# The incidence turned by transfers in place of TensorE from group 3 on, and the inverses taken between the steps of the variance

**Profiler page.** One profiled execution on the slowest core, in us unless ns is written; L12 is line 12 of the kernel. 1 busy time (PEld: TensorE's weight loads), 2 busy tenths in 40 slices (PEclk: granted clock), 3 DMA queues, 4 the chain that ended last, 5 costly groups with the idle time before them and its releaser, 6 DMA issues. The chain is left out here.

```text
span 539.1 us, 14048 instructions
## 1 busy us (share of the span) xinstructions
PE 526.5 (98%) x4126; PEld 491.5 (91%) x4126; DVE 441.6 (82%) x1051; ACT 441.2 (82%) x816; POOL 442.6 (82%) x487
## 2 busy tenths in 40 slices
PE   8999999999999999999999999999999999999992
PEld 7799999999999999999999999999999999999982
DVE  4777889878789887888978888988888978878887
ACT  4868898888899888898888888988888988887751
POOL 4688988888888888988889888888988888888553
PEclk9999999999999999999999999999999999999998
DMA  8144344334324334424423434413434423333112
GB/s 249 59 83 116 97 101 117 77 81 114 108 86 117 82 80 111 116 78 117 88 73 112 117 78 117 110 53 110 117 78 117 108 66 99 97 71 89 40 39 79
DMA packets 60777, 51.86 MB, mean 96 GB/s; under 512 B 6484, under 2 KB 56408, under 8 KB 60760
## 3 DMA queue, kind: packets, MB, share of 16 engines
q1 hardware_dynamic: 60760, 51.65, 36.4%
HBM read 34.80 MB, written 16.84 MB: 96 GB/s over the span
## 5 line engine op out<-in xcount | busy, mean ns | idle before, releaser
L1120 PE MATMUL ps_v<-w_hi,h_hi 128*128 128x258 f32 x512 | 134.9, 285 | 1.0 <-DVE w_lo L892 1.0
L1120 PE MATMUL ps_v<-w_lo,h_hi 128*128 128x256 f32 x512 | 132.4, 282 | 0.0
L533 ACT ACTIVATE h_sb<-hid,b_col 128x512 f32<-128x512 f32 x128 | 87.4, 683 | 47.4 <-PE hid L1087 47.3
L424 POOL TENSOR_TENSOR sq_pair<-h_sq 128x512 f32<-128x512 f32 x63 | 97.7, 1570 | 32.6 <-ACT h_sq L546 32.6
L1120 PE MATMUL ps_v<-w_hi,h_lo 128*128 128x258 f32 x512 | 104.9, 287 | 0.2 <-DVE h_lo L754 0.2
L1087 PE MATMUL hid<-u_hi,w_hi 128*128 128x512 f32 x256 | 102.9, 402 | 0.0
L1087 PE MATMUL hid<-u_hi,w_lo 128*128 128x512 f32 x256 | 99.8, 390 | 0.0
L1120 PEld LDWEIGHTS ps_v<-w_hi,h_hi 128*128 128x128 f32 x512 | 97.5, 190 | 1.2 <-DVE w_lo L892 1.2
L1120 PEld LDWEIGHTS ps_v<-w_lo,h_hi 128*128 128x128 f32 x512 | 96.3, 188 | 0.0
L602 ACT ACTIVATE out_sb<-z_sb,z_shift,z_rstd 128x256 f32<-128x256 f32 x120 | 62.5, 590 | 35.8 <-DVE z_shift L819 35.8
L754 DVE TENSOR_TENSOR h_lo<-h_sb,h_hi 128x1024 fp32r<-128x1024 f32 x64 | 86.2, 1347 | 3.6 <-ACT h_hi L541 3.0
(11 more groups left out here) (142 smaller groups left out, 1120.7 us busy)
## 6 DMA issues: line engine op xcount, KB each, us to landing
x_sb<-in_x SPq DMA_DIRECT2D x32, 512.0 KB, 6.1
out<-out_sb SPq DMA_DIRECT2D x30, 512.0 KB, 2.9
adj_sb<-in_adj SPq DMA_DIRECT2D x32, 256.0 KB, 5.9
d_inv_all<-d_inv_rows SPq DMA_DIRECT2D x30, 256.0 KB, 5.2
w_rows<-in_L_gnn_W SPq DMA_DIRECT2D x2, 512.0 KB, 5.6
out<-out_sb SPq DMA_DIRECT2D x3, 256.0 KB, 2.1
d_inv_rows<-d_inv SPq DMA_DIRECT2D x30, 2.0 KB, 1.4
gamma_all<-in_L_gnn_gamma SPq DMA_DIRECT2D x1, 256.0 KB, 7.0
```

What stands on the lines that cost most here:

```text
L424: nc.gpsimd.tensor_tensor(sq_pair[:, i], h_sq[:, 2 * i], h_sq[:, 2 * i + 1], ALU.add).then_inc(pair_ready, 1)
L533: nc.scalar.activation(h_sb[:, hb], ps_hid[hb % 2][:, :], ACT.Relu, bias=b1_col[:, hb:hb + 1]).then_inc(h_ready, 1)
L1120: last = nc.tensor.matmul(ps_v[:, b, 0:n], h[:, hb, nodes_b], w[:, hb, 0:n], start=(piece == 0 and i == 0), stop=(piece == 2 and i == 1))
```

**Old kernel.**

- median of the runs: 541.19 us
- profiled execution, its own time: 540.91 us
- profiled execution, span: 539.1 us
- PE busy: 526.5 us (98%)
- DVE, ACT, POOL busy: 441.6, 441.2, 442.6 us (82% each)
- DMA queue q1: 51.65 MB, 36.4% of 16 engines
- start of `square_incidence` in two iterations that follow each other: 256.71 and 272.80 us

**Task.**

```python
def hypergraph_conv(x, adj, W, b):
    H = (adj != 0).astype(x.dtype)             # incidence, 128 x 128 a graph
    w = adj.reshape(N, -1)[:, :C]              # the first row of adj
    xw = jnp.einsum('ncd,hd->nch', x, W)
    Dn = 1 / jnp.einsum('nce,ne->nc', H, w)    # 0 where the sum is 0
    Be = 1 / H.sum(axis=1)                     # 0 where the sum is 0
    m = Be[:, :, None] * jnp.einsum('nce,nch->neh', H, xw)
    return Dn[:, :, None] * jnp.einsum('nce,neh->nch', H, m) + b

h = layer_norm(relu(hypergraph_conv(x, adj, W1, b1)), gamma, beta)   # 512 wide
y = hypergraph_conv(h, adj, W2, b2) + x                              # 256 wide
out = layernorm(x + y)
```

**Patch.** From group 3 on, the transposes of the incidence leave TensorE and the copy of them leaves ScalarE. SyncE issues four transposing transfers from `inc_bf` to `inc_t_bf`, one per graph, in iteration g for group g+3, behind the spreading of g+2's inverse degrees; what read the transpose waits for the transfers. On VectorE the sums of g+2 are read, made safe and inverted between the four small steps of the variance, ahead of the incidence of g+3 and of the rows of v; `d_inv` follows the incidence and also waits for it and for `s_done`, and so keeps the transfers behind it safe. On GpSimd `edge_columns` goes ahead of the additions of the squares; nothing else moves there. On ScalarE `h_block` of blocks 2 and 3 go ahead of `h_high` of 0 and `v_high` of 1, each in its turn. The sums of products, their sizes and their parts are unchanged.

```diff
             return not (isinstance(k, int) and grp(k, off) < 3)
+        def by_dma(k, off):
+            return not (isinstance(k, int) and grp(k, off) < 3)
+        def wait_inc_t(eng, k, off):
+            if by_dma(k, off):
+                wait(eng, inc_t_in[off % 2], 16 * G4 * (k + off // 2 - (1 - off % 2)))
+            else:
+                wait(eng, inc_t_ready, grp(k, off) + 1)
         def whole(k, off, i):
...
                 wait(sp, d_rows_out, 16 * (g - 1))
                 sp.dma_start(d_inv_all[:, p], d_inv_rows[p].rearrange("i j -> (i j)").partition_broadcast(P)
                              ).then_inc(d_all_in[p], 16)
+            def turn_incidence(k, off):
+                p = off % 2
+                for j in range(G4):
+                    sp.dma_start(inc_t_bf[:, p, j], inc_bf[:, p, j], transpose=True).then_inc(inc_t_in[p], 16)
             def store(k, off):
...
                 g = grp(k, off)
-                if exists(k, off + 4):
+                if first:
+                    load_adj(k, off + 4)
+                    load_adj(k, off + 5)
+                    turn_incidence(k, off + 3)
+                elif exists(k, off + 4) and not (isinstance(k, int) and g == 1):
                     load_adj(k, off + 4)
                 if not (isinstance(k, int) and k == 0):
                     store(k, off - 2)
                 if exists(k, off + 2):
                     spread_d_inv(k, off + 2)
+                    if exists(k, off + 3) and not first:
+                        turn_incidence(k, off + 3)
                     wait(sp, u_done, DB * (g + 1))
                     wait(sp, xb_ready, 2 * (g + 1))
...
                     split_inverses(k, off + 2)
                     weigh_high(k, off + 2)
+                if exists(k, off + 3):
+                    edge_columns(k, off + 3)
                 add_pair(k, off, 0)
                 add_pair(k, off, 1)
                 add_squares(k, off)
                 z_scale(k, off - 1, (0, 1))
-                if exists(k, off + 3):
-                    edge_columns(k, off + 3)
                 if exists(k, off + 2):
                     low_at(k, off + 1)
...
-                if isinstance(k, int) and g == 0:
+                if g == 0:
                     last.then_inc(first_inc_ready, 1)
-                elif isinstance(k, int) and g == 2:
+                elif g == 2:
                     last.then_inc(third_inc_ready, 1)
-                if not in_parts(k, off):
-                    last = nc.scalar.activation(whole(k, off, 0), turned_inc(k, off)[:, 0:256].bitcast(BF16), ACT.Copy)
+                last = nc.scalar.activation(whole(k, off, 0), turned_inc(k, off)[:, 0:256].bitcast(BF16), ACT.Copy)
                 last.then_inc(inc_t_ready, 1)
...
                     u_high(k, off + 1, db)
-                copy_inc_t(k, off + 3)
                 weigh_edges(k, off + 2)
...
                 h_block(k, off, 0)
                 h_block(k, off, 1)
                 v_high(k, off - 1, 0)
+                h_block(k, off, 2)
                 h_high(k, off, 0)
-                h_block(k, off, 2)
+                h_block(k, off, 3)
                 v_high(k, off - 1, 1)
-                h_block(k, off, 3)
                 h_high(k, off, 1)
                 square(k, off, 0)
                 square(k, off, 1)
                 u_high(k, off + 1, 0)
-                if exists(k, off + 3):
-                    copy_inc_t(k, off + 3)
                 u_high(k, off + 1, 1)
                 if exists(k, off + 2):
...
             def incidence(k, off):
                 g, p = grp(k, off), off % 2
                 wait(dve, adj_in[p], loads(k, off))
-                wait(dve, inc_turned, g - 1)
+                if by_dma(k, off - 2):
+                    wait_inc_t(dve, k, off - 2)
+                else:
+                    wait(dve, inc_turned, min(g - 1, 3) if isinstance(k, int) else 3)
                 wait(dve, sums_done, g - 1)
                 nc.vector.tensor_scalar(inc_bf[:, p], adj_sb[:, p], 0.0, None, ALU.not_equal
...
-            def inverses(k, off):
+            def safe_sums(k, off):
                 g = grp(k, off)
                 wait(dve, sums_read, g + 1)
                 nc.vector.tensor_scalar(safe[:, :], sums8, TINY, None, ALU.max).then_inc(sums_safe, 1)
+            def invert(k, off):
+                g = grp(k, off)
                 wait(dve, sums_safe, g + 1)
                 wait(dve, edge_inc_ready, g)
                 wait(dve, edge_high_ready, g - 3)
                 nc.vector.reciprocal(inv[:, :], safe[:, :]).then_inc(inv_ready, 1)
+            def invert_degrees(k, off):
+                g = grp(k, off)
                 wait(dve, inv_ready, g + 1)
+                if exists(k, off + 1) and not (isinstance(k, int) and g < 3):
+                    wait(dve, inc_ready, g + 2)
+                    wait(dve, s_done, g)
                 nc.vector.scalar_tensor_tensor(d_inv[:, off % 2], sums8[:, G4:2 * G4], 0.0, inv[:, G4:2 * G4],
                                                ALU.is_gt, ALU.mult).then_inc(d_inv_ready, 1)
+            def inverses(k, off):
+                safe_sums(k, off)
+                invert(k, off)
+                invert_degrees(k, off)
             def scale_at(k, off):
                 g, p = grp(k, off), off % 2
...
                     last_iteration(k, off)
                     return
+                inverted = exists(k, off + 2)
+                both = (0, 1)
                 sum_squares(k, off - 1)
-                h_means(k, off - 1, (0, 1))
-                h_variances(k, off - 1, (0, 1))
+                h_mean_of(k, off - 1, both)
+                if inverted:
+                    read_sums(k, off + 2)
+                h_mean_square(k, off - 1, both)
+                if inverted:
+                    safe_sums(k, off + 2)
+                h_raw_of(k, off - 1, both)
+                if inverted:
+                    invert(k, off + 2)
+                h_var_of(k, off - 1, both)
                 if exists(k, off + 3):
                     incidence(k, off + 3)
+                if inverted:
+                    invert_degrees(k, off + 2)
                 scale_at(k, off + 1)
                 v_rows(k, off - 1, 0)
-                if exists(k, off + 2):
-                    read_sums(k, off + 2)
                 v_rows(k, off - 1, 1)
-                if exists(k, off + 2):
-                    inverses(k, off + 2)
                 low_v(k, off - 1, 0)
                 h_low(k, off, 0)
...
             def turn_incidence(k, off):
                 g = grp(k, off)
                 wait(pe, inc_ready, g + 1)
-                if isinstance(k, int) and g in (2, 3):
+                if g == 2:
                     pe.wait_ge(at_ready, 2)
-                    wait(pe, inc_t_ready, g)
-                else:
-                    wait(pe, at_ready, g - 1)
                 for j in range(G4):
                     last = nc.tensor.transpose(turned_inc(k, off)[:, j * 64:(j + 1) * 64].bitcast(BF16), inc_bf[:, off % 2, j],
...
                 elif isinstance(k, int) and g == 2:
                     pe.wait_ge(third_inc_ready, 1)
                 else:
-                    wait(pe, inc_t_ready, g + 1)
+                    wait_inc_t(pe, k, off)
                 if isinstance(k, int) and g == 3:
                     pe.wait_ge(t_ready, 1)
...
                 wait(pe, edge_high_ready, g - 2)
                 if isinstance(k, int) and g == 1:
                     pe.wait_ge(u_lo_ready, 2)
-                elif exists(k, off + 1) and not (isinstance(k, int) and g == 0):
-                    wait(pe, inc_t_ready, g + 2)
+                elif isinstance(k, int) and g == 2:
+                    pe.wait_ge(inc_t_ready, 3)
                 for j in range(G4):
...
                 second(k, off, 1)
-                turn_incidence(k, off + 3)
                 second(k, off, 2)
...
                 mix(k, off - 1, 1)
                 make_u(k, off + 1, 0)
                 make_u(k, off + 1, 1)
-                if exists(k, off + 3):
-                    turn_incidence(k, off + 3)
                 second(k, off, 0, (0,))
                 mix(k, off - 1, 2)
```

More of the change, by code:

```diff
@@ L135, in hypergraph_block @@
         d_all_in = [sem(f"d_all_in{p}") for p in range(2)]
+        inc_t_in = [sem(f"inc_t_in{p}") for p in range(2)]
         ones_ready = sem("ones_ready")
@@ L413, in weigh_high @@
                 g, p = grp(k, off), off % 2
-                wait(pool, inc_t_ready, g + 1)
+                wait_inc_t(pool, k, off)
                 wait(pool, s_done, g - 1)
@@ L580, in weigh_edges @@
                 g, p = grp(k, off), off % 2
-                wait(act, inc_t_ready, g + 1)
+                wait_inc_t(act, k, off)
                 wait(act, s_done, g - 1)
@@ L589, in weigh_edges @@
                 else:
+                    act.wait_ge(inc_t_ready, g + 1)
                     wait(act, inv_ready, g + 1)
@@ L760, in sum_squares, with h_mean_of @@
```

(30 more changed lines are left out.)

**After the run.** New time over old: 1.0223, so slower.

The changed kernel takes 553.32 us (median; 553.04 to 553.68) against 541.17 us before: ratio 1.0223, 95% interval 1.0211 to 1.0235. It is 12.15 us slower. The forecast was 533.6 us.

A forecast was written before the change was run, and what follows sets the result against it. The prediction took TensorE as the bound: 0.28 us off each of 29 groups, 8.1 us, less a few tenths for altered waits, so 7.6 us off 541.2 gave 533.6 us, range 531.5 to 541.5 us.

The forecast's parts named there:

- That nothing would take TensorE's place: In the stretch the change touches, whatever leaves TensorE's stream shortens the 16.09 us iteration, if nothing replaces it as last wait.
- a few tenths lost to altered waits elsewhere: Allowance for altered waits outside the hidden transfers; 7.6 us was taken off 541.2.
- That the four transposes would give back 0.28 us in each of 29 groups, 8.1 us: Behind `make_u` on TensorE: transposes 0.20 us plus 0.08 us for the change of kind, 8.1 us in all.
- change of kind: The second layer's first matmul behind the transposes takes 0.20 us to the next instead of 0.12, costing another 0.08 us.
- That the other engines' path has slack: ScalarE's copy is off the path; inverses fill VectorE's pauses and give GpSimd work sooner; nothing counted for either.
- That the transfers would be hidden: Four transposing transfers follow at about 262, `sums` wants them at 273.47 or 0.28 earlier, leaving about 11 us.
- The strongest way to the other side: Transfers one after another from 266.7, 2.1 us each, end 1.9 us late: about 588 us; slower by over 0.2%: chance 0.20.

**Why the prediction was wrong.**

**That nothing would take TensorE's place (wrong, and the main step).** The prediction named TensorE as the bound, saw its stream full, and reckoned that whatever leaves it shortens the iteration, with "a few tenths lost to altered waits elsewhere". It gave no term at all to the move of a copy of 0.19 us on GpSimd, `edge_columns` (`group_w` in the traces), and that move is the main cause of the measured outcome. The copy had stood between `z_rstd` and `at_lo`, just while VectorE issued `z_shift`. Without it `at_lo`, which reads two operands from SBUF, starts 0.07 us ahead of `z_shift`, which also reads two, and `z_shift` ends only with it: 1.22 us in place of 0.16. ScalarE's normalisation and, behind it, the hidden blocks that TensorE's accumulators wait for come late, and so do VectorE's sums, `at_sb` and `v_sb`. `at_sb` starts 3.57 or 3.64 us behind the end of `z_rstd`, against 3.21 us with the copy put back; that is 0.40 us in the mean, nearly all of the 0.41 us by which the iteration is longer (16.50 against 16.09). With the copy put back the changed kernel took 541.31 us instead of 553.32; with the copy alone moved in the kernel before it took 552.6 instead of 541.09. Either way it is 11.5 to 12 us. With the copy left moved and `at_lo` made to wait for `z_shift`, `z_shift` was back at 0.16 us and the kernel took 548.24 us: 5.1 us came back, and the wait holds `at_lo` back by 0.24 us, which is 7.0 us in 29 iterations.

**That the four transposes would give back 0.28 us in each of 29 groups, 8.1 us (the size nearly right, the use wrong).** From the start of `make_u` to the second product behind the transposes took 2.18 us before (263.84 to 266.02) and 1.91 us without them, with the copy put back (264.02 to 265.93): 0.27 us. The reason given for a part of it was wrong, since the first product takes 0.20 us to the next one behind `make_u` too (265.73 to 265.93), so that no "change of kind" was saved. But the iteration didn't become shorter: 16.10 us before, 16.09 us with the transposes gone and the copy put back. Another bound lay right under TensorE's.

**That the other engines' path has slack (wrong).** That path is a ring, a closed chain of waits from one iteration into the next, and it is closed without TensorE. With the copy put back its turn reads, from one end of `z_rstd` (256.86) to the next: GpSimd's `at_lo` and `xb_sb`, and VectorE's incidence behind them until 259.77; `d_inv` and `at_sb`, then `v_sb`, and ScalarE's `v_hi` at 261.95; ScalarE without a pause until `h_sq` at 266.04; `h_lo`, `sq_pair`, `sq_all`, `z_var` and `z_rstd` until 272.88. That is 16.02 us, and 16.09 us in the mean of the turns. TensorE follows it: the starts of its `square_incidence` were 16.08 or 16.09 us apart before, and lie 16.02 to 16.04 and 16.14 to 16.16 us apart by turns now, as the ends of `z_rstd` do. Before, the stretch to `v_hi` took 4.82 us (256.37 to 261.19), against 5.09 us here, and `at_sb` moved from 2.84 to 3.21 us behind `z_rstd`. The new orders didn't do that: with them alone in the kernel before, `d_inv` between the incidence and `at_sb` but without the waits added for the transfers, `at_sb` started 2.90 us behind `z_rstd`, and the kernel took 541.5 us. What the change added to the ring is the wait of `d_inv` for the end of the incidence: with it `at_sb` starts 0.30 us behind that end, and without it at that end. Three runs, all with the copy put back, bear out that the ring sets the length: with another 0.35 us an iteration off TensorE (three products left out) the kernel took 541.35 us, with GpSimd's `at_lo` cut from 1.27 to 0.21 us it took 537.44 us, and with `d_inv` and its wait taken out from ahead of `at_sb` 537.73 us. With ScalarE's old order put back as well the kernel took 540.81 us; there `h_lo` ran into `edge_inc` (1.78 us in place of 1.23), so the run doesn't show what an earlier `h_lo` would give.

What stays open is the rest of the 8 us. No run got below 537.4 us. In both of the faster ones an operation of VectorE that reads two operands from SBUF was held by `edge_inc` on GpSimd (`v_lo` 1.50 us in place of 0.69, `h_lo` 1.46 in place of 1.23), and the earlier inverses had brought `edge_inc` forward; that this collision is all that is missing was read from the traces and not tried.

**That the transfers would be hidden (right, with a margin far smaller than said).** No engine waited for them. But the prediction had them issued at about 262 and left 11 us. With the copy put back the degrees go out at 260.00, 0.7 us behind the store of 512 KB, and land behind it, 4.5 us later; the spread is issued at 264.46, and the four transposes from 264.84 on, 1.23 us each. The last is issued at 268.53 and lands 2.4 us later, at 270.9, while `sums` starts at 273.61. That leaves 2.7 us. Hidden they were, but not free: the wait of `d_inv` for the incidence, which keeps them safe, is the one that lengthened the ring. The strongest way to the other side, transfers of 2.1 us worked one after another, didn't come about; the outcome was slower by a way that the prediction didn't name.

**What to carry to other kernels.**

A bound of 100% busy on one engine says nothing of how near the next ring is: before counting on what leaves the busy engine, close the others' ring (each operation, what it waits for, once around) and compare its turn with the iteration. Do it for the changed kernel, with the waits that the change adds. On a kernel that keeps VectorE and GpSimd both busy, a small operation can be worth more as a spacer than as work: ask of each reordering which long operation of GpSimd will start just ahead of which operation of VectorE that reads two operands from SBUF. An operation on four columns that lasts as long as its neighbour on GpSimd is the mark of it.

**What the runs showed of the hardware.**

- An operation of VectorE with two operands in SBUF, started while a GpSimd operation that reads SBUF was under way, ended behind it by its own length less about 0.15 us: `z_shift` (0.16 us alone) 0.02 us behind `at_lo`, and `v_lo` (0.69) 0.54 us and `h_lo` (1.23) 1.08 us behind `edge_inc`. They took 1.22, 1.50 and 1.46 us. The other way round GpSimd waits: the copy `group_w`, 0.19 us, took 0.66 and 1.19 us while VectorE worked on `v_lo` or `h_lo`, with the copy alone moved, and ended 0.05 us behind them.
- The incidence has one operand in SBUF, and still it ended 0.28 us behind GpSimd's `xb_sb` wherever that was in its way (0.87 us with the copy put back); where it wasn't, the incidence took 0.45 us (with `at_lo` small). The Trainium skill, page "SBUF — State Buffer", section "Who interferes with whom", says that `tensor_scalar`, where its operands allow it, can enter a mode that uses two ports and can then contend with GpSimd. That the incidence ran in such a mode is not shown by a row here, only that its time goes with `xb_sb`.
- A transposing transfer of one 128x128 bfloat16 tile within SBUF took 1.23 us of SyncE's queue to issue, against 0.3 to 0.5 us for a plain one, and landed after 2.4 us. The 116 of them added 18,560 packets, 160 each.
- The 2 KB of inverse degrees landed after 1.4 us before, issued some 3.6 us behind the 512 KB store, and after 3.3 us in the changed kernel, issued 0.45 us behind that store, which itself landed after 3.5 us (medians).
